# A shifted-window self attention in which each tile of 128 queries meets only the 128 keys of its own tile

## The chip, the cores and the metric

The kernel runs on all 8 NeuronCores of one Trainium2 chip, each on two of 16 images, without exchange between them. The metric is the device time of the slowest core in microseconds. The engines of a core: PE (TensorE, matmuls; PEld are its weight loads), DVE (VectorE), ACT (ScalarE), POOL (GpSimd), and SP (SyncE), which here issues all DMA. Each works through its own list in order and waits on semaphores of the others.

## What is computed

Four transformer blocks in a row on 256 tokens of 128 channels per image. The change lies in the self attention of the second block, which works in windows of 64 tokens, shifted by 32, with 16 heads of 8 channels:

```python
WIN, SHIFT = 64, 32
def _self_attn(h, w_qkv, b_qkv, w_so, b_so):
    B, L, _ = h.shape                                  # L = 256
    qkv = jnp.roll(h @ w_qkv + b_qkv, -SHIFT, axis=1)
    qkv = qkv.reshape(B, L // WIN, WIN, 3, H, D)
    q, k, v = (qkv[:, :, :, 0], qkv[:, :, :, 1], qkv[:, :, :, 2])
    scores = jnp.einsum('bnqhd,bnkhd->bnhqk', q, k) / jnp.sqrt(D)
    attn = jax.nn.softmax(scores, axis=-1)
    o = jnp.einsum('bnhqk,bnkhd->bnqhd', attn, v).reshape(B, L, C)
    return jnp.roll(o, SHIFT, axis=1) @ w_so + b_so
```

Around it: an evidence and expert block before; then a top-16 cross attention over 1601 context tokens, a gated MLP; a third block with a plain self attention over all 256 tokens, cross attention and MLP; a last cross attention.

## The kernel before

The program is a row of stages with a barrier of all engines between two: `evidence`, `experts`, `prepare` and `attention` for self1, then the same two for cross1, `mlp`, and so on. Line numbers are those of the kernel before, as in its profile.

`prepare` (L132) normalises the tokens, turns them to channels x tokens (L307), scales and shifts them on ACT (`copy`, L357), projects q, k and v, splits q and k into three bfloat16 parts, and writes them to DRAM (`q_parts`, `k_self`, `v_self`).

`attention` (L529) serves both self attentions and the three cross attentions. A step is one image b and one quad g of four heads; the two images have eight steps, step s = 4b + g. There are only four pairs of buffers `ks_self[g]`, `qs_self[g]`, one per quad, so image 1 needs each of them loaded anew. What is done for a step, with the names that `attention_order` gives to the events:

- `fill(s,i)`: PE, scores of one tile of 128 queries with all 256 keys for four heads (four matmuls of 256 columns, `fill`, L831). DVE takes their negative maximum (`tile`, L1041). There are two per step.
- `split(s)`: POOL splits the maxima into three bfloat16 parts (`split_shift`, L771 to L774).
- `shift(s)`: PE turns them (L838), ACT copies them (`copy_shift`, L944), and SP sends them by DMA into three rows of `qs_self[g]` (`send_shift`, L675), so that the next scores come out with the maximum taken off.
- `unit(s,u)`: PE, scores again but keys x queries (`unit_scores`, L848), 128 keys with 256 queries for two heads, four units per step; ACT takes the exponential (`exp_unit`, L962).
- `weigh(s,c)`: PE, the values weighed with 128 keys' exponentials (`weigh`, L868), four matmuls of 256 columns, into one PSUM tile for the step. c = 0 starts the sum, c = 1 ends it.
- `copy(s)`, `sum(s)`: ACT copies the result to SBUF (`copy_sums`, L971), PE turns it (`turn_sums`, L878), DVE divides by the sums of weights (`normalise`).
- `turn(b)`, `project(b)`: PE turns and projects an image's output, DVE adds it to `X` (L1090).

The windows are made by constant rows of `ks_self` and `qs_self`: -30000 is added to each score between two windows. All 256 x 256 scores are computed.

`attention_order` (L452) writes out one list of these events for all engines; each engine takes from it what is its own. The table `PACE` holds seven numbers per kind of attention: `lead`, by how many units the fills run ahead of the units, `lag` from the last fill of a step to its shift, and the units after which `weigh`, `copy`, `sum`, `turn` and `project` follow. For self attention they are (7, 2, 1, 1, 2, 3, 4) at four units per step.

The reload: where the list has `weigh(s,1)` of image 0, SP waits until that weighing is done and then issues three loads of k and one of q for the same quad of image 1 (`reload`, L678; `load_k` L433, `load_q` L438). Behind `weigh(1,1)` it first loads v of image 1 (L667) once POOL has padded the last quad of v of image 0. `send_shift` is issued by SP too, in the order of the list. The first fill of a step waits for both loads of its quad:

```python
if i == 0:
    pe.wait_ge(k_loaded[g], k_before + b * K_LOADS + K_LOADS)
    pe.wait_ge(q_loaded[g], q_before + b * 16 + 16)
```

## Time and profile before

| | us |
|---|---|
| three runs | 1273.69, 1290.55, 1295.48 (median 1290.55) |
| profiled execution, span of the slowest core | 1286.7 |
| `prepare` of self1 | 213.4 to 232.7 |
| `attention` of self1 | 232.67 to 293.09 |
| PE, DVE, ACT busy in the whole span | 956.1, 782.9, 686.6 |

Times in the rows below are us from the span's start on the slowest core. In a timeline row stand the start, the duration, engine, line, operation, out<-in, form and count, and in brackets the idle time before it with what ended it; a row of several instructions runs from the first start to the last end. Matmuls overlap, so what a group of them costs is better read from its start to the start of the next. `PEclk` is the granted clock of TensorE as a share of 2.4 GHz; its two levels are 1.2 and 2.4 GHz.

### The profile page before, as it was taken

How to read it: one execution, taken by the hardware profiler on the slowest of the kernel's cores; microseconds unless marked ns; L12 is line 12 of the kernel's file. 1: busy time of each engine (PE TensorE's matmuls, PEld its weight loads, DVE VectorE, ACT ScalarE, POOL GpSimd, SP SyncE). 2: the span in 40 equal slices, each digit the busy share in tenths (PEclk: the TensorE clock that was granted, in tenths of full speed). 3: DMA queues.
4: the chain of work that ended last, by engine and by line, in shares of the span. 5: the costliest groups of instructions: out<-in, count | busy, mean ns of one | idle time of the engine just before them, and what ended most of it. 6: DMA issues, size and time to landing. Idle time of an engine off the chain costs nothing. (4 is left out here: it accounts for less than half of the span.)

```text
span 1286.7 us, 17648 instructions; the slowest of 8 cores (1264.7 to 1286.7 us)
## 1 busy us (share of the span) xinstructions
PE 956.1 (74%) x6414; PEld 473.1 (37%) x6414; DVE 782.9 (61%) x1214; ACT 686.6 (53%) x1280; POOL 153.2 (12%) x380
## 2 busy tenths in 40 slices
PE   6546897583666776767667864849999975899997
PEld 5334775231443222223222242412444433244443
DVE  3444202432667999999999023529877712887770
ACT  0333122351545676666666942533887873387776
POOL 4010010111654000000000001101000000100000
PEclk9967865575667899898999975867999987799999
DMA  3797500303894012011101113111141221114100
GB/s 90 168 159 196 110 3 15 104 25 98 125 136 81 1 34 60 6 29 35 29 1 30 29 32 99 43 42 41 36 94 36 59 59 41 41 35 94 35 2 9
DMA packets 75211, 76.05 MB, mean 59 GB/s; under 512 B 10215, under 2 KB 66679, under 8 KB 72983
## 3 DMA queue, kind: packets, MB, share of 16 engines
q1 hardware_dynamic: 75126, 74.93, 26.9%
q8 instruction: 51, 0.84, 0.3%
q14 instruction: 34, 0.28, 0.1%
HBM read 51.62 MB, written 23.09 MB: 58 GB/s over the span
## 5 line engine op out<-in xcount | busy, mean ns | idle before, releaser
L962 ACT ACTIVATE cross_probs<-cross_st_ps,cross_exp_bias 128x512 f32<-128x512 f32 (+1 forms) x624 | 409.3, 695 | 62.4 <-PE cross_st_ps L848 60.9
L1041 DVE TENSOR_REDUCE cross_partial<-cross_s_ps 128x1 f32<-128x512 f32 (+1 forms) x416 | 259.1, 664 | 65.0 <-PE cross_s_ps L831 63.3
L831 PE MATMUL cross_s_ps<-ks_cross,qs_cross 128*128 128x512 bf16 (+1 forms) x768 | 232.5, 371 | 86.7 <-DVE cross_rest L1031 59.1
L848 PE MATMUL cross_st_ps<-qs_cross,ks_cross 128*128 128x256 bf16 (+1 forms) x1248 | 241.1, 281 | 12.7 <-ACT cross_probs L962 6.5
L868 PE MATMUL cross_pv_ps<-cross_probs,cross_v_pad 128*32 128x256 f32 (+1 forms) x2496 | 204.2, 400 | 14.4 <-issue 13.5
L950 ACT ACTIVATE cross_below<-cross_st_ps 128x512 bf16<-128x512 f32 (+1 forms) x208 | 127.4, 613 | 102.8 <-PE cross_st_ps L848 102.6
L848 PEld LDWEIGHTS cross_st_ps<-qs_cross,ks_cross 128*128 128x128 bf16 (+1 forms) x1248 | 108.8, 101 | 131.1 <-ACT cross_probs L962 52.8
L831 PEld LDWEIGHTS cross_s_ps<-ks_cross,qs_cross 128*128 128x128 bf16 x768 | 68.0, 102 | 228.9 <-DVE cross_partial L1041 81.8
L1027 DVE MAX8 cross_top_a<-cross_s_ps 128x8 f32<-128x1601 f32 x64 | 116.4, 1819 | 43.5 <-PE cross_s_ps L831 43.3
L1019 DVE MAX8 cross_top_b<-cross_rest 128x8 f32<-128x1601 f32 x64 | 116.3, 1819 | 0.0
L1031 DVE MATCH_REPLACE8 cross_rest<-cross_top_a,cross_s_ps 128x1601 f32<-128x1601 f32 x64 | 116.2, 1816 | 0.0
L857 PE MATMUL cross_st_ps<-cross_below,neg_ident_bf_sb 128*128 128x512 bf16 (+1 forms) x208 | 85.2, 410 | 13.0 <-ACT cross_below L950 10.2
L868 PEld LDWEIGHTS cross_pv_ps<-cross_probs,cross_v_pad 128*32 128x32 f32 (+1 forms) x2496 | 50.6, 109 | 84.5 <-issue 68.6
L1041 DVE TENSOR_REDUCE self_stat<-self_s_ps 128x4 f32<-128x1024 f32 x32 | 39.0, 1224 | 45.3 <-PE self_s_ps L831 45.3
L962 ACT ACTIVATE self_probs<-self_st_ps,self_exp_bias 128x512 f32<-128x512 f32 x64 | 43.3, 683 | 34.8 <-PE self_st_ps L848 34.2
L1070 DVE RECIPROCAL cross_inv<-cross_st_ps 128x8 f32<-128x8 f32 x24 | 4.7, 198 | 83.0 <-PE cross_st_ps L878 83.0
L771 POOL CAST cross_shift_parts<-cross_stat 128x8 bf16<-128x8 f32 x24 | 4.5, 190 | 412.6 <-DVE cross_stat L1058 215.1
L900 PE MATMUL cross_st_ps<-w_mod_sb,w_ctx_sb 128*128 128x256 f32 (+1 forms) x56 | 26.0, 559 | 34.2 <-DMA w_mod_sb<-ctx_turned 19.1
L980 ACT ACTIVATE w_first_sb<-cross_st_ps,cols_sb 128x256 bf16<-128x256 f32 (+1 forms) x28 | 12.7, 452 | 53.4 <-DMA k_cross<-w_first_sb 39.7
L831 PE MATMUL self_s_ps<-ks_self,qs_self 128*128 128x256 bf16 x128 | 25.5, 340 | 18.9 <-DMA ks_self<-k_self 18.9
L749 POOL COPY cross_v_pad<-cross_v_nat 128x384 f32<-128x384 f32 (+1 forms) x48 | 15.4, 354 | 181.5 <-PE cross_pv_ps L868 167.1
L857 PEld LDWEIGHTS cross_st_ps<-cross_below,neg_ident_bf_sb 128*128 128x128 bf16 (+1 forms) x208 | 21.3, 103 | 38.2 <-ACT cross_below L950 34.5
(264 smaller groups left out, 1052.5 us busy)
## 6 DMA issues: line engine op xcount, KB each, us to landing
ks_cross<-k_cross SPq DMA_DIRECT2D x72, 300.2 KB
cross_v_nat<-v_cross SPq DMA_DIRECT2D x6, 768.0 KB
k_cross<-w_first_sb SPq DMA_DIRECT2D x24, 192.0 KB
qs_cross<-q_parts SPq DMA_DIRECT2D x24, 150.0 KB, 6.9
q_parts<-cross_q_parts SPq DMA_DIRECT2D x18, 192.0 KB, 2.2
v_cross<-w_mod_sb SPq DMA_DIRECT2D x24, 128.0 KB
qs_self<-q_parts SPq DMA_DIRECT2D x16, 150.0 KB, 2.7
k_cross<-ctx_parts SPq DMA_DIRECT2D x6, 384.0 KB, 7.8
```

Of the source, the lines that this page charges most:

```text
L749: last = pool.tensor_copy(v_pad[g % 2][0:p, c0:c1, :, 0:D], v_heads[0:p, c0:c1, HQ * g:HQ * g + HQ, :])
L831: last = pe.matmul(s_ps[:, at:at + c1 - c0], qs[g][:, h, qt * 128:qt * 128 + 128], ks[g][:, h, c0:c1], start=True, stop=True)
L848: last = pe.matmul(bank("unit", s, u)[0:size[c], i * nq * 128:(i + 1) * nq * 128], ks[g][:, h, c * 128:c * 128 + size[c]], qs[g][:, h, q0 ...
L857: pe.matmul(bank("unit", s, u)[0:n, :], neg_ident[:, 0:n], below[:, at_unit % 3, :], start=False, stop=True, skip_group_check=True).then_i ...
L868: last = pe.matmul(pv_ps[32 * h:32 * h + 32, 0:nq * 128], v_pad[g % 2][0:size[c], c, h, :], probs[0:size[c], (s * NCH + c) % P_RING, h * n ...
L900: pe.matmul(bank("side", j)[:, 0:n], w_k, side_in[j % SIDE][:, 0:n], start=True, stop=True)
L950: act.activation(below[0:n, at_unit % 3, :], bank("unit", s, u)[0:n, :], ACT.Relu, scale=-1e20).then_inc(below_ready, 1)
L962: act.activation(probs[0:n, at_chunk % P_RING, p0:p0 + BANK], bank("unit", s, u)[0:n, :], ACT.Exp, bias=exp_bias[0:n, :]).then_inc(p_ready, 1)
L1019: dve.max(top_b[:, s % 2, i, :], rest[:, at_fill % 2, :]).then_inc(top_b_ready, 1)
L1027: dve.max(top_a[:, s % 2, i, :], s_ps[:, 0:nk]).then_inc(top_a_ready, 1)
L1031: dve.match_replace(rest[:, at_fill % 2, :], top_a[:, s % 2, i, :], s_ps[:, 0:nk], -3e38).then_inc(s_free, 1)
L1041: dve.tensor_reduce(out, s_ps[:, at:at + k * width].rearrange("p (k n) -> p k n", k=k), AX.X, ALU.max, negate=True).then_inc(s_free, 1)
```

## The change

The first self attention (`windowed=True`) works on tokens in the order 32, 33, ..., 255, 0, ..., 31, so that each window lies within one tile of 128 tokens:

- `prepare` writes the normalised tokens in that order (`roll=SHIFT`): the copy on ACT is two instructions, of 224 and of 32 columns.
- A fill is four matmuls of 128 columns (one tile of queries, the keys of the same tile), and the maximum is taken over 128 keys. There are still two per step.
- A unit is one tile of 128 keys with the 128 queries of the same tile for all four heads: two units per step in place of four.
- A weighing has 128 columns; each tile is started and ended by its own.
- The copy of the sums turns the order back: two instructions, of 32 and of 224 columns.
- The scores take one PSUM bank per slot, three slots; four banks are left for the rest (before: two slots of two banks, and three).
- The constant rows still part the two windows in each tile; their table loses its shift.
- `PACE` has a row of its own, (5, 2, 1, 1, 2, 3, 4), counted in units of which there are now two per step.

```diff
+        "window": (5, 2, 1, 1, 2, 3, 4)}
...
-                            ins = act.activation(turned[s][u % 2][:, 0:rows], turned_ps[s][:, 0:rows], ACT.Identity,
-                                                 bias=sh, scale=sc)
+                            for a, z, at in [(roll, rows, 0)] + ([(0, roll, rows - roll)] if roll else []):
+                                ins = act.activation(turned[s][u % 2][:, at:at + z - a], turned_ps[s][:, a:z], ACT.Identity,
+                                                     bias=sh, scale=sc)
...
-    SLOT, SLOTS = (4 * BANK, 1) if topk else (BANK, 3) if cross else (2 * BANK, 2)
+    SLOT, SLOTS = (4 * BANK, 1) if topk else (BANK, 3) if cross or windowed else (2 * BANK, 2)
...
+        if windowed:
+            return [[(h * nq + qt, qt * 128, qt * 128 + 128, h * 128) for h in range(HQ)] for qt in range(nq)]
...
+        if windowed:
+            return [(c, tuple(range(HQ))) for c in range(NCH)]
...
+                    q_start, width = (c * 128, 128) if windowed else (q0 * 128, nq * 128)
                     for i, h in enumerate(heads):
-                        last = pe.matmul(bank("unit", s, u)[0:size[c], i * nq * 128:(i + 1) * nq * 128],
-                                         ks[g][:, h, c * 128:c * 128 + size[c]], qs[g][:, h, q0 * 128:(q0 + nq) * 128],
+                        last = pe.matmul(bank("unit", s, u)[0:size[c], i * width:(i + 1) * width],
+                                         ks[g][:, h, c * 128:c * 128 + size[c]], qs[g][:, h, q_start:q_start + width],
                                          start=(i == 0), stop=not topk, skip_group_check=True)
...
+                    q_start, width = (c * 128, 128) if windowed else (0, nq * 128)
                     for h in range(HQ):
-                        last = pe.matmul(pv_ps[32 * h:32 * h + 32, 0:nq * 128], v_pad[g % 2][0:size[c], c, h, :],
-                                         probs[0:size[c], (s * NCH + c) % P_RING, h * nq * 128:(h + 1) * nq * 128],
-                                         start=(c == 0), stop=(c == NCH - 1))
+                        last = pe.matmul(pv_ps[32 * h:32 * h + 32, q_start:q_start + width], v_pad[g % 2][0:size[c], c, h, :],
+                                         probs[0:size[c], (s * NCH + c) % P_RING, h * width:(h + 1) * width],
+                                         start=(windowed or c == 0), stop=(windowed or c == NCH - 1))
...
+                    if windowed:
+                        act.activation(o_t[:, 0:SHIFT], pv_ps[:, T - SHIFT:T], ACT.Copy)
+                        act.activation(o_t[:, SHIFT:T], pv_ps[:, 0:T - SHIFT], ACT.Copy).then_inc(o_copied, 1)
...
-    window = (np.arange(T) - SHIFT) % T // WINDOW
+    window = np.arange(T) // WINDOW
```

What `attention_order` makes of it at three places. First PE, around the first fill of image 1, which reads `ks_self0` a second time. Before, from the end of step 0's weighing (`self1_v_pad0`) on:

```order
L868 MATMUL self1_pv_ps<-self1_probs,self1_v_pad0 32x256 x4
L831 MATMUL self1_s_ps<-ks_self3,qs_self3 128x256 x4
L848 MATMUL self1_st_ps<-qs_self1,ks_self1 128x256 x2
L838 MATMUL self1_st_ps<-ident_bf_sb,self1_shift_parts 24x128
L848 MATMUL self1_st_ps<-qs_self1,ks_self1 128x256 x2
L878 MATMUL self1_st_ps<-ident_f_sb,self1_o_t 128x128 x2
L868 MATMUL self1_pv_ps<-self1_probs,self1_v_pad1 32x256 x4
L831 MATMUL self1_s_ps<-ks_self3,qs_self3 128x256 x4
L848 MATMUL self1_st_ps<-qs_self1,ks_self1 128x256 x2
L848 MATMUL self1_st_ps<-qs_self2,ks_self2 128x256 x2
L868 MATMUL self1_pv_ps<-self1_probs,self1_v_pad1 32x256 x4
L831 MATMUL self1_s_ps<-ks_self0,qs_self0 128x256 x4
```

And in the changed program, from the same `weigh(0,1)` to `weigh(1,1)` and the fill behind it:

```order
L877 MATMUL self1_pv_ps<-self1_probs,self1_v_pad0 32x128 x4
L838 MATMUL self1_s_ps<-ks_self0,qs_self0 128x128 x4
L856 MATMUL self1_st_ps<-qs_self1,ks_self1 128x128 x4
L887 MATMUL self1_st_ps<-ident_f_sb,self1_o_t 128x128 x2
L877 MATMUL self1_pv_ps<-self1_probs,self1_v_pad1 32x128 x4
L838 MATMUL self1_s_ps<-ks_self0,qs_self0 128x128 x4
L856 MATMUL self1_st_ps<-qs_self2,ks_self2 128x128 x4
L845 MATMUL self1_st_ps<-ident_bf_sb,self1_shift_parts 24x128
L877 MATMUL self1_pv_ps<-self1_probs,self1_v_pad1 32x128 x4
L838 MATMUL self1_s_ps<-ks_self1,qs_self1 128x128 x4
```

The fill that reads `ks_self0` anew stood eleven rows behind the weighing that frees it; now it is the next row, and the same holds for `ks_self1` behind `weigh(1,1)`.

Second SP, from the first shift on (`shift_rows` are the sends of shifts, loads of `ks_self0` the first reload). Before:

```order
L675 DMA qs_self0<-self1_shift_rows0 3x8x128
L675 DMA qs_self1<-self1_shift_rows1 3x8x128
L433 DMA ks_self0<-k_self 24x1024 x3
L438 DMA qs_self0<-q_parts 75x1024
L675 DMA qs_self2<-self1_shift_rows0 3x8x128
L667 DMA self1_v_nat<-v_self 128x2x128
L433 DMA ks_self1<-k_self 24x1024 x3
```

In the changed program:

```order
L682 DMA qs_self0<-self1_shift_rows0 3x8x128
L682 DMA qs_self1<-self1_shift_rows1 3x8x128
L682 DMA qs_self2<-self1_shift_rows0 3x8x128
L435 DMA ks_self0<-k_self 24x1024 x3
L440 DMA qs_self0<-q_parts 75x1024
L682 DMA qs_self3<-self1_shift_rows1 3x8x128
L674 DMA self1_v_nat<-v_self 128x2x128
L435 DMA ks_self1<-k_self 24x1024 x3
```

One more shift now goes out ahead of the first reload, and each later reload stands behind the shift that stood behind it.

Third ACT, in the middle of the stage, in the changed program (`probs` are exponentials, `o_t` the two copies of the sums):

```order
L971 ACTIVATE self1_probs<-self1_st_ps,self1_exp_bias 128x512 x2
L953 ACTIVATE self1_shift_rows1<-self1_st_ps 24x128
L981 ACTIVATE self1_o_t<-self1_pv_ps 128x32
L982 ACTIVATE self1_o_t<-self1_pv_ps 128x224
L971 ACTIVATE self1_probs<-self1_st_ps,self1_exp_bias 128x512 x2
L953 ACTIVATE self1_shift_rows0<-self1_st_ps 24x128
```

A step had four exponentials there, with the shift's copy behind the second or third; now it has two, and the copy comes behind the second of a pair, the first unit of the next step.

## Rows read from the trace of the kernel before

**Rows 1.** The page's first line: span and cores

```profile
span 1286.7 us, 17648 instructions; the slowest of 8 cores (1264.7 to 1286.7 us)
```

**Rows 2.** Stretches: length; busy us PE, PEld, DVE, ACT, POOL; PEclk, DMA share, GB/s

```profile
232.67:293.10 60.43, 47.00 (x300) 20.93 (x300) 25.54 (x40) 26.80 (x50) 8.37 (x43) 0.69 0.14 41
...
248.40:271.40 23.00, 19.50 (x142) 9.15 (x140) 11.86 (x17) 12.48 (x24) 4.08 (x21) 0.81 0.21 61
...
271.40:275.20 3.80, 3.68 (x20) 1.42 (x19) 2.14 (x4) 1.71 (x4) 0.24 (x1) 0.53 0.00 0
```

**Rows 3.** Timeline, head of the first self attention: POOL, SP, PE, ACT

```profile
237.36 0.41 POOL L749 COPY self_v_pad<-self_v_nat 128x64 f32<-128x64 f32 x2 [4.10 <-DMA self_v_nat<-v_self]
...
239.38 5.57 SPq L675 DMA_DIRECT2D qs_self<-self_shift_rows  x2
...
241.45 0.61 PE L848 MATMUL self_st_ps<-qs_self,ks_self 128*128 128x256 bf16 x2 [1.43 <-DMA qs_self<-self_shift_rows]
...
242.10 0.69 ACT L962 ACTIVATE self_probs<-self_st_ps,self_exp_bias 128x512 f32<-128x512 f32 x1 [2.74 <-PE self_st_ps L848]
```

**Rows 4.** Timeline, PE at the lower clock: weigh, fill, unit; sum

```profile
244.21 1.08 PE L868 MATMUL self_pv_ps<-self_probs,self_v_pad 128*32 128x256 f32 x8
...
245.22 1.03 PE L831 MATMUL self_s_ps<-ks_self,qs_self 128*128 128x256 bf16 x4
...
246.05 1.06 PE L848 MATMUL self_st_ps<-qs_self,ks_self 128*128 128x256 bf16 x4
...
274.70 0.57 PE L878 MATMUL self_st_ps<-ident_f_sb,self_o_t 128*128 128x128 f32 x2
```

**Rows 5.** Timeline, PE at the higher clock: sum, weigh, fill, unit; ACT

```profile
250.04 0.46 PE L878 MATMUL self_st_ps<-ident_f_sb,self_o_t 128*128 128x128 f32 x2 [0.33 <-ACT self_probs L962]
...
250.42 0.74 PE L868 MATMUL self_pv_ps<-self_probs,self_v_pad 128*32 128x256 f32 x8
...
251.09 0.70 PE L831 MATMUL self_s_ps<-ks_self,qs_self 128*128 128x256 bf16 x4
...
251.62 0.43 PE L848 MATMUL self_st_ps<-qs_self,ks_self 128*128 128x256 bf16 x2
...
252.09 1.48 ACT L962 ACTIVATE self_probs<-self_st_ps,self_exp_bias 128x512 f32<-128x512 f32 x2 [1.48 <-PE self_st_ps L848]
```

**Rows 6.** Timeline, one reload and one shift: loads, exponential, copy, send

```profile
259.88 1.22 SPq L433 DMA_DIRECT2D ks_self<-k_self  x3
...
260.75 0.69 ACT L962 ACTIVATE self_probs<-self_st_ps,self_exp_bias 128x512 f32<-128x512 f32 x1 [0.48 <-PE self_st_ps L848]
...
261.14 0.42 SPq L438 DMA_DIRECT2D qs_self<-q_parts  x1
...
261.34 0.25 ACT L944 ACTIVATE self_shift_rows<-self_st_ps 24x128 bf16<-24x128 bf16 x1
...
261.61 0.72 SPq L675 DMA_DIRECT2D qs_self<-self_shift_rows  x1
```

**Rows 7.** DMA issues of 247 to 262 us; then all sixteen loads of qs_self

```profile
qs_self<-q_parts SPq DMA_DIRECT2D x3, 150.0 KB, 2.4
...
DMA to landing us min/median/max: 2.2/2.7/3.5
```

**Rows 8.** Timeline: fill(4,0), fill(7,0), the last sum, the last addition to X

```profile
253.50 0.70 PE L831 MATMUL self_s_ps<-ks_self,qs_self 128*128 128x256 bf16 x4
...
272.37 1.03 PE L831 MATMUL self_s_ps<-ks_self,qs_self 128*128 128x256 bf16 x4
...
287.09 0.49 PE L878 MATMUL self_st_ps<-ident_f_sb,self_o_t 128*128 128x128 f32 x2 [0.51 <-ACT self_o_t L971]
...
292.67 0.42 DVE L1090 TENSOR_TENSOR X<-X,self_gated 128x256 f32<-128x256 f32 x1
```

**Rows 9.** Timeline, ACT: an ACTIVATE of one column; a copy of the sums

```profile
233.96 0.20 ACT L937 ACTIVATE self_warm<-self_exp_bias 128x1 f32<-128x1 f32 x1
...
248.35 0.38 ACT L971 ACTIVATE self_o_t<-self_pv_ps 128x256 f32<-128x256 f32 x1 [0.36 <-PE self_pv_ps L868]
```

More of the change, by code:

```diff
@@ L30 @@
 ROW_END = ROW_MASK + NWIN
-PACE = {"topk": (34, 8, 5, 6, 8, 11, 14), "cross": (34, 3, 3, 4, 6, 8, 10), "self": (7, 2, 1, 1, 2, 3, 4)}
+PACE = {"topk": (34, 8, 5, 6, 8, 11, 14), "cross": (34, 3, 3, 4, 6, 8, 10), "self": (7, 2, 1, 1, 2, 3, 4),
+        "window": (5, 2, 1, 1, 2, 3, 4)}
 QUADS_AHEAD = 1
@@ L132, in prepare @@
 def prepare(nc, tag, X, items, columns, eps, raw_outs, norm_outs, norm_cols, w, bias_col, bias_rows, ident, weights_ready,
-            ctx_dram=None, turned_dram=None, load_ahead=None, load_first=None):
+            ctx_dram=None, turned_dram=None, load_ahead=None, load_first=None, roll=0):
     NI = len(items)
@@ L526, in attention_order, with attention @@
     return order
-def attention(nc, tag, X, q_parts, k_parts, v_rows, nk, w_sb, bias_row, gate, shared, store, next_k=None, topk=False, side=()):
+def attention(nc, tag, X, q_parts, k_parts, v_rows, nk, w_sb, bias_row, gate, shared, store, next_k=None, topk=False, side=(), windowed=False):
     NCH = (nk + 127) // 128
@@ L567, in attention @@
     units = [units_of(nq) for _, _, _, nq in steps]
-    order = attention_order(steps, [len(f) for f in fills], units, PACE["topk" if topk else "cross" if cross else "self"],
+    order = attention_order(steps, [len(f) for f in fills], units,
+                            PACE["topk" if topk else "cross" if cross else "window" if windowed else "self"],
                             len(side), topk)
@@ L970, in copy_sums @@
                         act.wait_ge(norm_ready, s)
-                    act.activation(o_t[:, 0:nq * 128], pv_ps[:, 0:nq * 128], ACT.Copy).then_inc(o_copied, 1)
+                    if windowed:
+                        act.activation(o_t[:, 0:SHIFT], pv_ps[:, T - SHIFT:T], ACT.Copy)
+                        act.activation(o_t[:, SHIFT:T], pv_ps[:, 0:T - SHIFT], ACT.Copy).then_inc(o_copied, 1)
+                    else:
+                        act.activation(o_t[:, 0:nq * 128], pv_ps[:, 0:nq * 128], ACT.Copy).then_inc(o_copied, 1)
                 def copy_side(j):
@@ L1871, in network, with self_attention @@
                     shared, nx, ev, ready("first"), load_windows, clear_self)
-        def self_attention(tag, n, mod_cols, gate):
+        def self_attention(tag, n, mod_cols, gate, windowed):
             before = (int(n) - 1) * B * 16
@@ L1881, in self_attention @@
                     [("split_q", scale, q_parts), ("split", 1.0, k_self), ("rows", 1.0, v_self)], mod_cols,
-                    w["qkv" + n], cols["qkv" + n], v_rows["qkv" + n], shared["ident_f"], ready("rest"), load_first=load_first)
+                    w["qkv" + n], cols["qkv" + n], v_rows["qkv" + n], shared["ident_f"], ready("rest"), load_first=load_first,
+                    roll=SHIFT if windowed else 0)
             attention(nc, tag, X, q_parts, k_self, v_self, T, w["so" + n][:, 0, :], rows["so" + n][:, 0, :], gate, shared,
-                      {**store_self, "k_before": before * PARTS, "q_before": before})
+                      {**store_self, "k_before": before * PARTS, "q_before": before}, windowed=windowed)
         def cross_attention(tag, n, mod_cols, eps, gate, topk=False, side=()):
@@ L1896, in cross_attention @@
                       k_cross[kv + 1] if kv < 2 else None, topk, side)
-        self_attention("self1", "1", MSA, gates[:, 0, :])
+        self_attention("self1", "1", MSA, gates[:, 0, :], True)
         cross_attention("cross1", "1", MCA, 1e-6, gates[:, 1, :], True, context_items(1, ctx_turned) + context_items(2, ctx_normed))
@@ L1905, in network @@
         store_self["rows_before"] = 2 * QUADS * 16
-        self_attention("self2", "2", SA2, gates[:, 3, :])
+        self_attention("self2", "2", SA2, gates[:, 3, :], False)
         cross_attention("cross2", "2", None, 1e-6, None)
```

## Prediction

> **What bounds the kernel now.** The page comes first: one execution spans 1286.7 us on the slowest core [rows 1]. The median of the three times is 1290.55 us, so 3.85 us lie around the span if the profiled execution is taken as that median; all sums below are made against 1286.7 + 3.85. The three times lie 22 us apart (1273.69 to 1295.48), and about 2% is what a measurement of this kernel can tell from no change.
>
> Next the table by stretches and the timeline, for the first self attention alone. It runs from 232.67 to 293.09 us: 60.4 us [rows 2], under 5% of the span. That is the ceiling of any gain, and the parts that no width touches (loads at its head, projection at its tail) are a good part of it. In its middle, from 248.4 to 271.4 us, PE is busy 19.5 of 23.0 us [rows 2]: there it is matmul time that counts, and the reader is to see that the reload of the keys and queries of the second image causes no wait. In the old program, fill(4,0), the first that needs reloaded keys, starts at 253.50 us [rows 8], the end of a run of matmuls; the reload was sent a whole step earlier.
>
> The head is bound by something else: POOL waits 4.10 us for v to land before it pads it, and only then splits the shifts of step 0; these go out by DMA at 239.38 us, and PE starts unit(0,0) at 241.45 us, 2.07 us later [rows 3].
>
> **What is cheaper.** Fills and units keep their four 128-partition operands but read 128 columns where they read 256. I price a group by its start to the next group's start, at both clocks. A fill of four matmuls took 0.83 us at the lower clock (245.22 to 246.05) [rows 4] and 0.53 us at the higher (251.09 to 251.62) [rows 5]. If the column part halves with the clock, it is 0.60 at the lower clock and 0.23 is fixed; half the columns then cost 0.53 low, 0.38 high. A unit is now four such matmuls too. The weighing of values went from 1.01 low (244.21 to 245.22) [rows 4] and 0.67 high (250.42 to 251.09) [rows 5] by the same split to 0.67 low, 0.50 high; to its end (1.08 and 0.74 now) to 0.74 low, 0.57 high. The turn of the sums stays: 0.57 low [rows 4], 0.38 high [rows 5]. ACT loses half of its exponentials and DVE half of each reduction; neither engine bounds the middle, where ACT is busy 12.48 and DVE 11.86 of 23.0 us [rows 2]. The rings in PSUM grow from two to three slots of scores and from three to four banks for the rest, which can only take waits away, and the constant rows change their values, not their size: nothing for either.
>
> **What is added.** The split copies add one short ACTIVATE each. One of a single column took 0.20 us [rows 9], which I take as the price of the second piece. In `prepare` it stands twice on the path to q, k and v: +0.4 us. In the attention the copy of the sums goes from 0.38 us [rows 9] to about 0.6 us.
>
> **What moves.** This decides. With two units to a step and a lead of five units, fills run 2.5 steps ahead instead of 1.75. So fill(4,0), and likewise fill(5,0), fill(6,0) and fill(7,0), come right behind the weighing that frees their buffers, as the order of PE shows. SP waits for that weighing before it issues the reload, and PE, which runs in order, waits for the reload before it does anything else: units, weighing and shifts of the steps in flight are queued behind. Further, SP now has one more shift to send ahead of the reload.
>
> The loop thus closed, from one such fill to the next:
> - fill, unit, sum, weigh, fill on PE: 0.53 + 0.53 + 0.57 + 0.67 + 0.53 = 2.83 us low; 2.02 us high.
> - From the unit behind them to its exponential 0.65 us low (241.45 to 242.10) [rows 3], 0.47 us high (251.62 to 252.09) [rows 5].
> - The exponential, then the copy of the shift behind it on ACT: 0.58 + 0.25 us, then 0.02 us to the send on SP [rows 6].
> - The send holds SP 0.72 us [rows 6], 0.76 with the gap; three loads of k take 1.26 us until the load of q starts (259.88 to 261.14) [rows 6].
> - The load of q lands after 2.4 us in the median of this stretch [rows 7], 0.05 us more to PE.
>
> Sum: 8.81 us low, 7.82 us high. Low, PE works for 2.83 us, a unit, the turn of a shift and a weighing to its end in it, and has nothing to do for the other 4.4 us or so.
>
> **The sum.** Three stretches.
> 1. To fill(4,0). unit(0,0) stays at 241.45 us, as the landing of v sets it. The send of shift 1 and its landing put unit(1,0) 0.65 + 0.58 + 0.25 + 0.02 + 2.07 = 3.57 us later, at 245.02. Its exponential, shift copy and send, the reload and its landing take 0.65 + 0.58 + 0.25 + 0.02 + 0.76 + 1.26 + 2.4 + 0.05 = 5.97: fill(4,0) at 251.0 us, against 253.50 [rows 8]: -2.5 us.
> 2. fill(4,0) to fill(7,0): three loops, and 0.45 us once for the load of v that SP issues in between. 26.9 us low, 23.9 high, against 18.87 us now (253.50 to 272.37) [rows 8]: +8.0 or +5.0 us.
> 3. fill(7,0) to the end. No load is left, but unit(6,0) and unit(7,0) each wait for the shift sent one unit before: low 2.83 + 2 x 3.57 = 10.0 us to unit(7,0) (the projection of image 0 fills the last of these waits). Then a unit and three rounds in a row of sum, two weighings, copy: 0.53 + 3 x (0.57 + 0.67 + 0.74 + 0.6 + 0.1) = 8.6. From the last sum to the end the kernel needs 6.0 us as now (287.09 to 293.09) [rows 8]. 24.6 us low, 21.6 high by the same steps, against 20.7 us now: +3.9 or +0.9 us.
>
> With +0.4 for `prepare`: +9.8 us if PE stays at the lower clock, +3.8 us at the higher.
>
> **Which clock.** The granted clock was 0.81 from 248.4 to 271.4 us, where PE had short waits only, and 0.53 (the lower level, 1.2 GHz, nearly throughout) from 271.4 to 275.2 us although PE was busy 3.68 of 3.80 us there [rows 2]; what ran just before were the small matmuls of the projection. So rows show a fall even without a wait. The loop above has a wait of 4.4 us in each 8.8. I take a value nearer to the low end: **+8.0 us, 1298.5 us**.
>
> The Trainium skill, page "TensorE: Matmul & The Clock Gate", section "HAM oscillation — how this bites in real kernels", says that bursts of matmuls with a wait for DMA between them start each burst at the lower clock. By that rule alone the sum would be +9.8 us; by the 0.81 of the middle it would be +3.8. No row before the change has such waits in the middle of this stage, so the trace does not settle it.
>
> **The rivals.**
> - *The loads are hidden anyway* (ends on the other side). If the reload were there in time, a step would cost PE about 4.0 us low (two fills, two units, sum, two weighings), or at the higher clock the 3.39 us of the shift's round trip. Six steps from unit(1,0), then 14.6 (low) or 12.8 us from unit(7,0) to the end: the end at about 283.3 or 278.5 us with the 0.4, some 12 us earlier: 1278.5 us. For it speaks that a fill needs little else. Against it: the order leaves nothing between the weighing and the fill but the wait, and a load needs 2.2 us at the very least [rows 7]. The sign turns only where each of the four waits is 2.0 us shorter than I have it.
> - *The clock holds*: same waits, +3.8 us, 1294.3 us.
> - *The loads land late*: q in 3.5 us, its slowest [rows 7], in place of 2.4, four times, at the lower clock: +9.8 + 4.4 = +14.2, 1304.8 us. For it: the reload now shares the queues with a shift and a load of v; against it: less is in flight in the middle than at the head, where the slow one was.
> - *The change does nothing to the time* (within 2 us): the stage's saving and its waits cancel. It needs waits 1.5 to 2.5 us shorter, about the higher clock with faster landing: 1290.5 us.
>
> **Chances.** Forecast (clock mostly low) 50%, clock holds 20%, loads late 15%, cancel 7%, hidden 8%. The forecast's own range is 1294 to 1302 us. From the cases alone the range would run from 1290 to 1305; the times shown lie 22 us apart for one and the same kernel, so a median of a few runs moves by some 8 us either way, and the range is 1284 to 1311. No case reaches 2% (26 us): faster 0.02, same 0.94, slower 0.04, where the tails are that spread and the late loads together.
>
> **What would show it.** In the table of waits, PE at the line of the fills waits for the loads of ks_self or qs_self four times in this stage for over 3 us each, 16 to 19 us in all; now there is none in its middle. Timeline: fill(4,0) near 251 us after the head, the next ones 8 to 9 us apart; the send of a shift directly ahead of each reload on SP. The stage is 64 to 70 us long. Busy time of ACT in the stage falls by about 9 us (16 exponentials of 0.69 us less [rows 6], 10 short copies more) from 26.80 us [rows 2], that of PE too, and neither brings anything. The stage's granted clock falls below its 0.69 [rows 2]. I am wrong if the fills do not wait (then hidden, the stage near 48 us), if they wait under 2.5 us, or if the time moves outside of this stage, where nothing was edited.

## Result and profile after

The changed kernel took 1289.11 us (median of four runs, 1285.86 to 1297.75). The kernel before got a fourth run beside it, of 1272.38 us; its median is now 1282.12 us, and by the two medians the change costs 7.0 us. Over the runs in the faster of the two states that a program on all 8 cores shows, the ratio is 1.0135 with a 95% interval of 1.007 to 1.020, about 17 us slower where 8.0 had been forecast. A later repetition gave 1.0112 (1.0079 to 1.0144), 14 us. Both intervals lie above 1, and neither goes past the 2% named in the prediction: the change makes the kernel slower, by 0.7 to 2.0%.

The time itself lies in the stated range of 1284 to 1311 us, but below the forecast's own 1294 to 1302. That says little, since the base of the sum, 1290.55 us, was a median of three runs that lie 22 us apart.

The place is the forecast one. First line of the page after, to be held against [rows 1]:

```profile
span 1284.1 us, 17640 instructions; the slowest of 8 cores (1274.5 to 1284.1 us)
```

Table by stretches of the kernel after, slowest core (columns as in [rows 2]): the whole attention stage, from fill(4,0) to the last wait, and the rounds at its end.

```profile
218.03:285.11 67.08, 35.56 (x300) 22.13 (x300) 16.91 (x40) 16.61 (x42) 8.36 (x43) 0.58 0.14 37
236.51:262.36 25.85, 10.50 (x105) 6.77 (x106) 5.45 (x12) 5.50 (x15) 2.87 (x15) 0.63 0.14 42
...
275.95:285.11 9.16, 6.04 (x30) 3.45 (x30) 2.19 (x8) 0.89 (x4) 0.00 (x0) 0.50 0.00 0
```

The stage grew from 60.4 to 67.1 us while its work shrank: PE is busy 11.4 us less than in [rows 2], ACT 10.2 us less. The middle, where PE had been busy 85% of the time, is now busy 41%. The granted clock of the middle, 0.63, is a mean of two things: 0.50 to 0.51 while PE works behind a wait, and up to 0.79 in a wait, where PE does nothing:

```profile
245.65:248.57 2.92, 2.92 (x27) 2.01 (x27) 1.45 (x4) 0.69 (x1) 0.00 (x0) 0.50 0.00 0
253.96:256.89 2.93, 2.93 (x28) 2.02 (x29) 1.45 (x4) 0.69 (x1) 0.00 (x0) 0.51 0.00 0
257.40:262.39 4.99, 0.00 (x1) 0.03 (x1) 0.00 (x0) 0.73 (x4) 0.87 (x5) 0.79 0.21 63
```

Table of PE's waits in this stage (line, what it waited for: us in all, times, longest):

```profile
PE self_s_ps L838 <- DMA ks_self<-k_self: 30.8, 6, 8.2
PE self_st_ps L856 <- DMA qs_self<-self_shift_rows: 3.8, 4, 1.3
```

The four fills in the timeline (columns as in the rows before the prediction), with one whole loop between the last two:

```profile
236.51 0.58 PE L838 MATMUL self_s_ps<-ks_self,qs_self 128*128 128x128 bf16 x4 [4.72 <-DMA ks_self<-k_self]
...
245.65 0.58 PE L838 MATMUL self_s_ps<-ks_self,qs_self 128*128 128x128 bf16 x4 [5.63 <-DMA ks_self<-k_self]
...
253.96 0.58 PE L838 MATMUL self_s_ps<-ks_self,qs_self 128*128 128x128 bf16 x4 [4.68 <-DMA ks_self<-k_self]
254.34 0.63 PE L856 MATMUL self_st_ps<-qs_self,ks_self 128*128 128x128 bf16 x4
...
254.76 0.63 PE L887 MATMUL self_st_ps<-ident_f_sb,self_o_t 128*128 128x128 f32 x2
...
255.33 0.66 PE L877 MATMUL self_pv_ps<-self_probs,self_v_pad 128*32 128x128 f32 x8
...
255.91 0.61 PE L838 MATMUL self_s_ps<-ks_self,qs_self 128*128 128x128 bf16 x4
...
256.31 0.63 PE L856 MATMUL self_st_ps<-qs_self,ks_self 128*128 128x128 bf16 x4
...
256.99 0.69 ACT L971 ACTIVATE self_probs<-self_st_ps,self_exp_bias 128x512 f32<-128x512 f32 x1 [1.29 <-PE self_st_ps L856]
...
257.57 0.25 ACT L953 ACTIVATE self_shift_rows<-self_st_ps 24x128 bf16<-24x128 bf16 x1
...
257.85 0.72 SPq L682 DMA_DIRECT2D qs_self<-self_shift_rows  x1
...
258.61 1.25 SPq L435 DMA_DIRECT2D ks_self<-k_self  x3
259.91 0.37 SPq L440 DMA_DIRECT2D qs_self<-q_parts  x1
...
262.39 0.59 PE L838 MATMUL self_s_ps<-ks_self,qs_self 128*128 128x128 bf16 x4 [5.07 <-DMA ks_self<-k_self]
```

fill(4,0), (5,0), (6,0) and (7,0) wait 4.72, 5.63, 4.68 and 5.07 us, 20.1 in all (the other 10.7 of the 30.8 are the first loads at the head). From 253.96 on one loop can be followed: PE works its way to the unit at 256.31, then exponential, copy of the shift, send, three loads of k, the load of q, and 2.48 us later the next fill. The waits carry the name of `ks_self`, but a fill waits for k and q, and q is issued last. The table of DMA issues from 232 to 263 us gives the median time from the issue of q to its landing; it leaves under 0.2 us to the fill:

```profile
qs_self<-q_parts SPq DMA_DIRECT2D x4, 150.0 KB, 2.3
```

The eight cores say more than the slowest alone. The stage lasted 54.3 to 60.4 us on them before, at granted clocks of 0.88 to 0.69; after, 66.2 to 69.2 us at 0.50 to 0.60. Mean over the cores, us:

| | to fill(4,0) | to fill(7,0) | to the end | stage |
|---|---|---|---|---|
| before | 20.4 | 18.1 | 19.2 | 57.6 |
| after | 18.4 | 26.2 | 22.9 | 67.5 |
| after, repetition | 18.7 | 26.2 | 22.4 | 67.3 |

### The profile page after: what moved, and what is told of

Read it like the earlier page. It is cut to its first block and busy times, and to the rows that moved or that the text cites. A ratio compares the mean times of both kernels' runs of the same rounds, so it can differ in the third digit from the quotient of the medians.

```text
span 1284.1 us, 17640 instructions; the slowest of 8 cores (1274.5 to 1284.1 us)
## 1 busy us (share of the span) xinstructions
PE 936.5 (73%) x6414; PEld 464.9 (36%) x6414; DVE 774.4 (60%) x1214; ACT 677.4 (53%) x1274; POOL 153.2 (12%) x380
## 5 line engine op out<-in xcount | busy, mean ns | idle before, releaser
L971 ACT ACTIVATE cross_probs<-cross_st_ps,cross_exp_bias 128x512 f32<-128x512 f32 (+1 forms) x624 | 408.7, 694 | 61.8 <-PE cross_st_ps L856 60.1
L838 PE MATMUL cross_s_ps<-ks_cross,qs_cross 128*128 128x512 bf16 (+1 forms) x768 | 237.0, 377 | 81.7 <-DVE cross_rest L1044 57.9
L856 PE MATMUL cross_st_ps<-qs_cross,ks_cross 128*128 128x256 bf16 (+1 forms) x1248 | 241.1, 281 | 10.7 <-ACT cross_probs L971 6.5
L865 PE MATMUL cross_st_ps<-cross_below,neg_ident_bf_sb 128*128 128x512 bf16 (+1 forms) x208 | 85.2, 410 | 13.2 <-ACT cross_below L959 10.2
L1054 DVE TENSOR_REDUCE self_stat<-self_s_ps 128x4 f32<-128x512 f32 (+1 forms) x32 | 30.3, 957 | 61.4 <-PE self_s_ps L838 61.4
L971 ACT ACTIVATE self_probs<-self_st_ps,self_exp_bias 128x512 f32<-128x512 f32 x48 | 32.7, 684 | 50.9 <-PE self_st_ps L856 50.5
L838 PE MATMUL self_s_ps<-ks_self,qs_self 128*128 128x128 bf16 (+1 forms) x128 | 21.2, 316 | 40.9 <-DMA ks_self<-k_self 40.8
L756 POOL COPY cross_v_pad<-cross_v_nat 128x384 f32<-128x384 f32 (+1 forms) x48 | 15.4, 354 | 181.7 <-PE cross_pv_ps L877 167.6
```

The costliest lines, as they stand in the source:

```text
L756: last = pool.tensor_copy(v_pad[g % 2][0:p, c0:c1, :, 0:D], v_heads[0:p, c0:c1, HQ * g:HQ * g + HQ, :])
L838: last = pe.matmul(s_ps[:, at:at + c1 - c0], qs[g][:, h, qt * 128:qt * 128 + 128], ks[g][:, h, c0:c1], start=True, stop=True)
L856: last = pe.matmul(bank("unit", s, u)[0:size[c], i * width:(i + 1) * width], ks[g][:, h, c * 128:c * 128 + size[c]], qs[g][:, h, q_start:q ...
L865: pe.matmul(bank("unit", s, u)[0:n, :], neg_ident[:, 0:n], below[:, at_unit % 3, :], start=False, stop=True, skip_group_check=True).then_i ...
L971: act.activation(probs[0:n, at_chunk % P_RING, p0:p0 + BANK], bank("unit", s, u)[0:n, :], ACT.Exp, bias=exp_bias[0:n, :]).then_inc(p_ready, 1)
L1054: dve.tensor_reduce(out, s_ps[:, at:at + k * width].rearrange("p (k n) -> p k n", k=k), AX.X, ALU.max, negate=True).then_inc(s_free, 1)
```

## The experiments

The stage, on eight cores of one profiled execution, is the finer measure, since whole times of one kernel scatter by 1 to 2 per cent. "Span" is the mean over the cores, averaged over the runs that enter a ratio, against that of the kernel before on the same chip. The stage of the kernel before was profiled in one execution, at the start, and all stages are held against that.

| kernel | stage, mean (range) us | span | time ratio |
|---|---|---|---|
| before | 57.6 (54.3 to 60.4) | | 1 |
| changed, second time | 67.3 (64.4 to 69.4) | +14.7 | 1.0112 |
| changed, preparation unsplit | 67.3 (65.9 to 70.6) | +9.8 | |
| own buffers | 46.7 (44.9 to 48.3) | -13.0 | 0.989 |
| reload at the unit | 52.0 (49.3 to 56.2) | -7.7 | |
| lead 4 | 59.8 (57.8 to 61.5) | -2.1 | |
| before, lead 10 | 74.2 (71.2 to 78.7) | +7.3 | |
| dummies in the waits | 63.9 (60.1 to 67.9) | +6.8 | |
| lead 3 | 63.8 (62.1 to 65.5) | +9.4 | |
| reload at the unit, lead 4 | 45.6 (43.3 to 47.2) | -9.0 | 0.994 |
| own buffers, lead 6 | 40.4 (37.2 to 44.3) | -16.7 | 0.986 |
| wide, own buffers, lead 12 | 58.2 (54.6 to 60.7) | +0.3 | |

**Own buffers.** The second set lies in weights that are no longer used; its loads go out behind the first four sends of shifts. Left out below are the edits that make PE and SP use the second set; its matmuls read 79 rows in place of 128, and a fill stays at 0.40 us from start to start.

```diff
                         send_shift(*at)
+                        if windowed and at[0] < QUADS:
+                            load_k(sp, store, k_parts, 1, at[0], QUADS + at[0])
+                            load_q(sp, store, q_parts, 1, at[0], QUADS + at[0])
...
-                            reload(b + 1, g)
+                            if not windowed:
+                                reload(b + 1, g)
...
```

> Image 1 has its own four pairs of key and query buffers, filled ahead; the order of PE is that of the changed kernel, word for word, and only the reload's wait is gone. Theory (the four waits for the reload are the whole loss): the 20 us of PE waits before fill(4,0), (5,0), (6,0), (7,0) fall under 2 us; a step is then bound by the round trip of the shift or by PE, 3.4 to 4.0 us; first attention stage 47 to 52 us where the changed kernel has 67.1 us; time about 1.2% under the changed kernel. Rival A (the lower clock is what costs, the waits only move): PE waits at the units for the shift grow by over 8 us, stage 57 to 62 us. Rival B (the split copies, the barrier or other stages carry the loss): stage under 52 us, but the time within 0.3% of the changed kernel.

Measured: 46.7 us, just under the expected 47 to 52 and 20.8 less than the changed kernel, as much as its four waits; ratio to the kernel before 0.989 (0.985 to 0.993), which is 2.2 to 2.4% under the changed kernel where 1.2% had been expected. PE's waits on the slowest core:

```profile
PE self_s_ps L851 <- DMA ks_self<-k_self: 12.0, 3, 9.7
PE self_st_ps L869 <- DMA w_first_sb<-self_shift_rows: 2.2, 3, 1.6
PE self_st_ps L869 <- DMA qs_self<-self_shift_rows: 1.7, 3, 0.8
```

Only the head's loads are left, and the waits for the shift (in `qs_self` and, for image 1, in `w_first_sb`) stay at 3.9 us in all. With the order of the work unchanged the wait accounts for the whole loss and more; rivals A and B fall. The clock did not come back with it: on this core PE worked 10.4 of 11.2 us, without a wait for a load of k or q, and the granted clock stood at 0.50:

```profile
243.31:254.50 11.19, 10.37 (x101) 6.51 (x97) 4.90 (x10) 5.18 (x16) 2.69 (x14) 0.50 0.34 87
```

**Reload at the unit.** Keys and queries are last read by the unit, not by the weighing.

```diff
+                    elif windowed and what == "unit" and at[1] == NCH - 1 and at[0] < QUADS:
+                        sp.wait_ge(st_ready, units_before[at[0]] + NCH)
+                        load_k(sp, store, k_parts, 1, at[0])
+                        load_q(sp, store, q_parts, 1, at[0])
...
-                            reload(b + 1, g)
+                            if not windowed:
+                                reload(b + 1, g)
```

> Buffers shared as in the changed kernel, but SP issues the reload as soon as the last unit that reads the pair is through, not when its weighing is. Theory: between that unit and the fill PE has sum, two weighings, a fill, a unit, about 3 us, and the reload needs 1.7 us of issue and 2.3 us to land: waits of about 1 us in place of 5, loops of 5 to 5.5 us in place of 8.6; stage 51 to 56 us. Rival (the loads and not their place set it, because queues are shared with the shifts): loops stay above 7 us, stage over 62 us.

Timeline, two of its fills on the slowest core, and the load of q between them:

```profile
245.29 0.58 PE L843 MATMUL self_s_ps<-ks_self,qs_self 128*128 128x128 bf16 x4 [2.49 <-DMA ks_self<-k_self]
...
247.59 0.42 SPq L440 DMA_DIRECT2D qs_self<-q_parts  x1
...
250.78 0.59 PE L843 MATMUL self_s_ps<-ks_self,qs_self 128*128 128x128 bf16 x4 [1.87 <-DMA ks_self<-k_self]
```

Loops of 5.5 us on this core, stage 52.0 in the mean: as expected. The waits are 2 rather than 1 us on this core, because 3.2 us passed from the issue of q to the fill where I had put 2.3.

**Lead 4, and the kernel before with lead 10.** First two numbers of the changed kernel, then one of the kernel before, in this stage alone.

```diff
-        "window": (5, 2, 1, 1, 2, 3, 4)}
+        "window": (4, 1, 1, 1, 2, 3, 4)}
```

> Only two numbers of the pace: fills run 4 units ahead (two steps) in place of 5, the shift one unit after the last fill. fill(4,0) then stands behind fill, unit, sum and weighing after the weighing that frees its buffers. Theory: the loop loses the work that now stands ahead of the wait: unit to exponential 0.65, exponential and copy 0.83, send 0.74, k 1.26, q 2.4, a fill and a unit: 6.5 us in place of 8.6; three loops and a step more at the end: stage 60 to 64 us. Rival (the lead is not the cause, the round trip is what any order waits for): 66 us or more.

```diff
-"self": (7, 2, 1, 1, 2, 3, 4)}
+"self": (7, 2, 1, 1, 2, 3, 4), "ahead": (10, 2, 1, 1, 2, 3, 4)}
...
-    order = attention_order(steps, [len(f) for f in fills], units, PACE["topk" if topk else "cross" if cross else "self"],
+    order = attention_order(steps, [len(f) for f in fills], units, PACE["topk" if topk else "cross" if cross else "ahead" if tag == "self1" else "self"],
```

> The kernel before at full width, with fills 10 units (2.5 steps) ahead in the first self attention in place of 7: the distance in steps of the changed kernel. fill(4,0) then stands behind one unit and a sum after the weighing that frees its buffers. Theory (the distance between weighing and fill makes the waits): four waits for the reload of about 2.6 us each, stage 64 to 70 us against 60.4 us. Rival (narrow work, not the distance, takes the cover away): waits under 1 us each, stage 57 to 62 us.

The four fills of the kernel with lead 4, in the timeline of its slowest core:

```profile
246.60 0.58 PE L838 MATMUL self_s_ps<-ks_self,qs_self 128*128 128x128 bf16 x4 [2.76 <-DMA ks_self<-k_self]
...
253.63 0.59 PE L838 MATMUL self_s_ps<-ks_self,qs_self 128*128 128x128 bf16 x4 [3.40 <-DMA ks_self<-k_self]
...
260.21 0.44 PE L838 MATMUL self_s_ps<-ks_self,qs_self 128*128 128x128 bf16 x4 [2.98 <-DMA ks_self<-k_self]
...
266.85 0.42 PE L838 MATMUL self_s_ps<-ks_self,qs_self 128*128 128x128 bf16 x4 [3.15 <-DMA ks_self<-k_self]
```

The same four of the kernel before with lead 10:

```profile
237.80 1.01 PE L831 MATMUL self_s_ps<-ks_self,qs_self 128*128 128x256 bf16 x4 [3.11 <-DMA ks_self<-k_self]
...
248.84 1.01 PE L831 MATMUL self_s_ps<-ks_self,qs_self 128*128 128x256 bf16 x4 [5.64 <-DMA ks_self<-k_self]
...
258.74 1.01 PE L831 MATMUL self_s_ps<-ks_self,qs_self 128*128 128x256 bf16 x4 [3.62 <-DMA ks_self<-k_self]
...
268.43 1.01 PE L831 MATMUL self_s_ps<-ks_self,qs_self 128*128 128x256 bf16 x4 [3.35 <-DMA ks_self<-k_self]
```

Lead 4 takes the loop from 8.6 to 6.8 us (three loops in 20.25 us) and the stage to 59.8 us, just under the expected 60 to 64. The kernel before, otherwise untouched, gets four such waits from its lead alone and becomes the slowest of all, 74.2 us where 64 to 70 had been expected; I had put 2.6 us to each wait, and 3.1 to 5.6 stood there. So the distance makes the waits, with wide work or narrow. They are not its whole loss of 16.6 us: 5.3 us of it lie behind fill(7,0) (24.4 us to the end against 19.2), and I did not look for their cause.

**Lead 3.**

```diff
-        "window": (5, 2, 1, 1, 2, 3, 4)}
+        "window": (3, 2, 1, 1, 2, 3, 4)}
```

> Only two numbers of the pace of the changed kernel: fills 3 units (1.5 steps) ahead in place of 5. fill(4,0) then stands a whole step behind the weighing that frees its buffers, and the shift of a step only one fill ahead of the unit that needs it. Theory (each lead trades one wait for the other): waits for the reload under 0.5 us, but seven waits of the units for the shift of 2.5 to 3 us each; steps of 6.0 to 6.4 us, stage 62 to 68 us, no better than lead 4 (59.8 us mean). Rival (only the reload ever bound): stage 52 to 57 us.

PE's waits in its stage, slowest core:

```profile
PE self_st_ps L856 <- DMA qs_self<-self_shift_rows: 18.0, 8, 3.1
PE self_s_ps L838 <- DMA ks_self<-k_self: 12.4, 2, 10.3
```

63.8 us, as expected. No fill of image 1 waits any more, and the first unit of each of the eight steps waits for its shift instead, 18.0 us in all. With shared buffers and the reload behind the weighing the lead can be too long and too short at once.

**Reload at the unit with lead 4; own buffers with lead 6.** The two cures carried further, the first by the edits of two experiments above, the second by one row:

```diff
-        "window": (5, 2, 1, 1, 2, 3, 4)}
+        "window": (6, 1, 1, 1, 2, 3, 4)}
```

> Reload issued behind the last unit that reads the pair, and the pace of lead 4, the shift one unit after the last fill; buffers still shared. Theory: between that unit and the fill PE has four weighings or fills more, 4.3 us with a unit's wait in it, against 1.7 us of issue and 2.3 us of landing: waits for the reload under 0.7 us, steps of 3.5 to 4.2 us by PE and the shift's round trip; stage 47 to 51 us, as with own buffers (46.7 us mean); time 0.8 to 1.4% under the kernel before. Rival (the two partial cures do not add): stage 52 us or more.

> Own buffers for image 1 and fills 6 units ahead, the shift one unit after the last fill, which sends it two steps ahead of its unit. Theory: with no reload to wait for, a longer lead only takes the shift's round trip off the path: no wait for the shift behind the head, steps by PE alone (4.0 us at the lower clock, 2.9 at the higher), and a tail with one round of sums less: stage 41 to 45 us against 46.7 us (mean) of the own buffers with lead 5; time 1.1 to 1.7% under the kernel before. Rival (PE at the lower clock already binds): stage 45 to 47.5 us.

Table by stretches, reload at the unit with lead 4, slowest core: the stage and its middle.

```profile
226.22:273.01 46.79, 31.16 (x300) 18.79 (x300) 16.97 (x40) 16.12 (x42) 8.58 (x43) 0.68 0.23 54
241.00:258.00 17.00, 11.72 (x156) 7.23 (x155) 7.60 (x18) 8.68 (x24) 4.82 (x24) 0.98 0.28 66
```

The same of the own buffers with lead 6:

```profile
231.37:274.86 43.49, 31.46 (x300) 19.74 (x300) 16.90 (x40) 17.32 (x42) 8.50 (x43) 0.66 0.20 57
243.09:257.46 14.37, 12.31 (x161) 7.49 (x162) 7.96 (x17) 8.88 (x23) 4.77 (x24) 0.86 0.26 77
```

Its largest waits of PE in the stage:

```profile
PE self_s_ps L851 <- DMA ks_self<-k_self: 10.3, 2, 8.4
PE self_st_ps L858 <- POOL self_shift_parts L793: 6.3, 7, 2.0
```

45.6 and 40.4 us, both a little under what was expected; ratios to the kernel before 0.994 (0.990 to 0.998) and 0.986 (0.980 to 0.993). The first ratio misses its expectation: 0.6% under the kernel before, not 0.8 to 1.4%. The second version has the shortest stage here; by its time it can't be told from own buffers with lead 5 (0.989). No wait for a shift's DMA is left among its largest; PE now waits 6.3 us for POOL to split the maxima. The version with the reload at the unit needs no second set of buffers, and edits only the place of the reload and two numbers.

**Wide, own buffers, lead 12.** The order of the version with the shortest stage, in the kernel before: own buffers as above, and (for this stage alone)

```diff
-"self": (7, 2, 1, 1, 2, 3, 4)}
+"self": (7, 2, 1, 1, 2, 3, 4), "ahead": (12, 2, 1, 1, 2, 3, 4)}
```

> The kernel before at full width with own buffers for image 1 and fills 12 units (three steps) ahead: the order of the 40 us kernel (own buffers, lead of three steps), but all 256 by 256 scores. Theory (the narrow matmuls are worth something only where no wait stands): no wait for the reload, steps by PE, 4.4 to 6.0 us as before; stage 52 to 57 us, so that width is worth 12 to 16 us against the 40.4 us. Rival (the order, not the width, gave the gain): stage under 48 us.

The stage in the table by stretches, slowest core, to be held against the 43.49 us of own buffers with lead 6:

```profile
223.74:284.39 60.65, 46.84 (x300) 21.89 (x300) 25.24 (x40) 27.49 (x50) 8.55 (x43) 0.67 0.17 41
```

58.2 us in the mean, just over the expected 52 to 57, and no better than the kernel before. So in this order the narrow work is worth about 18 us in this stage (58.2 against 40.4). On the slowest cores PE was busy 15.4 us less (46.84 and 31.46) at a like clock (0.67 and 0.66). The changed kernel got none of it.

**Dummies in the waits.**

```diff
+                    if windowed and b == 1 and i == 0:
+                        pe.wait_ge(s_free, at_fill - SLOTS + 1)
+                        for _ in range(44):
+                            pe.matmul(s_ps[:, at_fill % SLOTS * SLOT:at_fill % SLOTS * SLOT + 128], ident, ident, start=True, stop=True)
```

> The changed kernel with 44 matmuls of 128 columns on constants put ahead of the wait of fill(4,0), (5,0), (6,0) and (7,0), into the bank that the fill overwrites: about 4.2 us of work at the lower clock in each wait of 4.7 to 5.6 us; the waits themselves stay. Theory (the wait costs twice: its own time, and the clock that PE is granted behind it): the granted clock of the middle rises from 0.63 to over 0.8, and the loop of 8.4 to 9.1 us gets shorter by the 0.7 to 1.0 us that its PE work and the way to the exponential take less: stage 62 to 65 us against 67.1 us. Rival (the clock does not follow what PE does in the waits, or costs nothing there): clock near 0.6, stage 66.5 to 68.5 us.

Table by stretches, slowest core: the stage and its middle.

```profile
222.89:290.80 67.91, 47.28 (x476) 33.98 (x476) 16.73 (x40) 16.62 (x42) 8.33 (x43) 0.65 0.15 37
241.78:267.42 25.64, 16.81 (x238) 13.74 (x239) 5.26 (x12) 5.50 (x15) 2.87 (x15) 0.85 0.16 43
...
241.78:243.46 1.68, 1.68 (x28) 1.21 (x29) 1.16 (x4) 0.69 (x1) 0.00 (x0) 1.00 0.00 0
250.06:253.00 2.94, 2.94 (x28) 2.03 (x29) 1.46 (x4) 0.69 (x1) 0.00 (x0) 0.50 0.03 6
```

The clock of the middle rose from 0.63 to 0.85. What counts is the clock while PE works: behind the first and the third wait the same work now took 1.68 us at 1.00, in place of 2.92 at 0.50; behind the other two it stayed at 0.50 on this core. In the mean of the cores the three loops took 23.5 in place of 26.2 us and the end 21.6 in place of 22.9; the stage was 63.9 us, 3.5 shorter although PE did more. This core, the slowest, gained almost nothing in its loops, where its loads of q took 2.8 us to land in the median (2.3 in the changed kernel above). So the price of the clock is a mean with much spread.

**Preparation unsplit.**

```diff
-                    roll=SHIFT if windowed else 0)
+                    roll=0)
```

> The changed kernel, with the copy in its preparation stage undone to one instruction of 256 columns; this leaves out the shift of the token order by 32, so the windows lie elsewhere, and the work of the attention is the same. Theory (the split costs one short copy, twice, on the path): the preparation stage gets 0.4 to 0.7 us shorter than the changed kernel's 19.8 us (mean of the cores, 18.4 to 20.3 from core to core); the attention stays at 66 to 69 us. Rival (the copy hides behind PE or DVE): preparation unchanged within 0.2 us.

The copy in `prepare`, in the timeline of the changed kernel:

```profile
202.74 0.80 ACT L359 ACTIVATE self_qkv_turned_norm<-self_qkv_turned_norm,columns 128x224 f32<-128x224 f32 x2 [1.68 <-PE self_qkv_turned_norm L308]
```

And of this one:

```profile
208.29 0.56 ACT L359 ACTIVATE self_qkv_turned_norm<-self_qkv_turned_norm,columns 128x256 f32<-128x256 f32 x1 [1.68 <-PE self_qkv_turned_norm L308]
```

Two pieces cost 0.24 us more, and there are two copies: 0.5 us. The stage of `prepare` shrank from 19.8 to 18.8 us in the mean, more than expected, but the four kernels with the unsplit copy lie between 18.8 and 19.4, the nine with the split one between 19.7 and about 20.1; 0.5 to 0.7 us is what it is worth.

**The change again.** The same kernel measured again at a later time, no edit.

> The changed kernel once more, beside the kernel before on one chip. Theory (the time moves by the first attention stage and 0.5 us of its preparation alone): stage 66 to 69 us (mean of the cores 67 to 68) against 57 to 58 us, 10 us or 0.8% of the time; ratio 1.004 to 1.014. Rival (something outside this stage costs as much again): ratio of 1.014 or more.

67.3 us for the stage, ratio 1.0112 (1.0079 to 1.0144): 14 us, of which the stage (9.7) and `prepare` (0.7) explain 10.4. The interval reaches down to that. The rival's 1.014 is just inside it.

## Why the prediction was right, and where a size was off

- **The mechanism held.** The fills stand directly behind the weighing that frees their buffers, PE waits in order for the round trip, and beside 0.6 us in `prepare` nothing else of the edit shows. Four waits of over 3 us, loops of 9.1, 8.3 and 8.4 us, fill(4,0) 18.5 us behind the start of the stage (forecast 18.3), the send of a shift ahead of each reload, a stage of 67.1 us: each stands in the rows above. The waits were 20.1 us in all, just over the forecast 16 to 19. Own buffers show that the waits are the loss and lead 10 that the distance makes them.
- **Stretch 1**: -2.5 us forecast, -2.0 in the mean of the cores.
- **Stretch 2**: +8.0 us at the lower clock, +5.0 at the higher; +8.1 in the mean. The terms moved against each other: fill, unit, sum, weighing, fill took 0.38 + 0.42 + 0.57 + 0.58 + 0.40 = 2.35 us, not 2.83. The rest of the loop came out 0.1 us longer than forecast. So PE was free earlier and waited longer, 4.7 to 5.1 us and not 4.4 (5.6 where the load of v came first).
- **Stretch 3**: +3.9 or +0.9 forecast, +3.7 in the mean. The stretch itself took 22.9 us in the mean, where the sum for the lower clock has 24.6.
- **A term that was mis-sized is the clock.** The step "a value nearer to the low end: +8.0" put the middle between both clocks. But the 2.4 us of work behind each of the four waits ran at 0.50 on all eight cores, in this execution and in the repetition, and the whole stage fell to 0.50 to 0.60. The 0.81 of [rows 2], which pulled me up, belonged to PE with short waits. The Trainium skill (page "TensorE: Matmul & The Clock Gate", section "HAM oscillation — how this bites in real kernels") says that a wait for DMA makes the next burst of matmuls start at the lower clock. The trace agrees: 0.50 and 0.51 behind the waits, and 1.00 behind some of them once they were filled with matmuls.
- **Another is the price of narrow work.** I took 0.53 us as the price of a wide fill at the higher clock and kept 0.23 us of it as fixed. The rows below, of the kernel before, show that the clock there was a steady 0.81 (slowest core, first line), neither 1.2 nor 2.4 GHz. On core 2 (the other lines), at 1.00, a wide fill took 0.44 us (239.05 to 239.49). Split the same way, 0.83 and 0.44 leave 0.05 us fixed and 0.44 us for a narrow fill at the lower clock; 0.38 to 0.42 were measured.

```profile
251.09:251.62 0.53, 0.53 (x9) 0.44 (x6) 0.00 (x0) 0.00 (x0) 0.00 (x0) 0.81 0.53 160
...
236.00:243.00 7.00, 5.60 (x51) 2.58 (x51) 4.09 (x8) 4.03 (x8) 0.96 (x5) 1.00 0.29 81
239.05 0.61 PE L831 MATMUL self_s_ps<-ks_self,qs_self 128*128 128x256 bf16 x4
239.49 0.38 PE L848 MATMUL self_st_ps<-qs_self,ks_self 128*128 128x256 bf16 x2
```

- **The base was one core, and the fit is partly luck.** I held the stage against 60.4 us of the slowest core, itself at 0.69. Other cores of the same execution needed 54.3 us at 0.88, and the mean is 57.6. Against that one core the change is +6.7, against the mean +9.9. The sum for the lower clock, +9.8 with `prepare`, looks like the measured 9.9 + 0.6, but two errors of like size cancel in it: it puts the stage at 18.3 + 26.9 + 24.6 = 69.8 us, 2.3 more than the mean of 67.5, and its base is 2.8 us above the mean.
- **The rivals.** "The loads are hidden" would have meant a stage near 48 us; it came true only where an experiment hid them (46.7). "The clock holds" falls by the 0.50 behind every wait, "the loads land late" by the 2.3 us that q took to land in the median, and "the change does nothing" by the 14 to 17 us.
- **Small slips in the sums.** The terms of the loop add up to 8.80 and 7.81 us; the low end of the hidden rival comes to about 284.0 us, not 283.3; of the ten short copies two stand in `prepare`, not in this stage. None moves the forecast.
- **What stays open.** By the ratios the whole time rose by 14 to 17 us, the two edited stages by 10 to 11. The mean span over the cores does not say where the rest lies: it rose by 4.5 us between the first two profiles (1275.8 to 1280.3), by 14.7 in the repetition, and by 9.8 in the kernel with the unsplit preparation, which differs by one copy. Between the first two profiles the stages ahead of `prepare`, which the edit leaves alone, took 7 us less. In the table of experiments the mean span follows the stage to within 5 us mostly (own buffers -13.0 and -10.9, lead 6 -16.7 and -17.2) and misses by 9 for the kernel before with lead 10. Behind the stage the rest of the program took 993 us in the first profile, 994 in one execution of the changed kernel and 1004 in the other; the ten other kernels, wide and narrow, lie between 992 and 1000. I found nothing there that the change touches. Executions scatter by as much as is missing, so the 4 to 7 us may well be scatter, but that is not shown.

## What to carry to other kernels

When work is made narrower, count the distance between the work that frees a buffer and the work that needs it filled again in microseconds, not in steps: half the units in a step and a lead of more steps turned a free reload into a wait, and a gain that own buffers put at up to 17 us (57.6 to 40.4) into a loss of 10. Behind each of these waits PE worked at the lower clock, so cost the stretch behind a wait at that clock, and do not count on the higher one as soon as the wait is gone: with own buffers it stayed low on the slowest core for 11 us of nearly full work. Free a buffer behind its last reader (here the unit), not behind the step's last work, and price a stage on all cores, reading the granted clock of each row from which a price is taken.

## What had not been expected of the hardware

- Half the columns halved the time of a fill: 0.38 to 0.42 us from start to start at the lower clock, 0.83 before [rows 4], with the same four weight loads.
- Work that computes nothing shortened a stage: 44 matmuls in each of four waits raised the clock of the middle from 0.63 to 0.85 and took 3.5 us off its mean.
- In one and the same execution the cores ran one stage of the kernel before at granted clocks of 0.69 to 0.88, 60.4 to 54.3 us. In its middle the slowest core stood at a steady 0.81, core 2 at 1.00.
- At the end of the changed stage PE was busy 6.0 of 9.2 us and the clock stood at 0.50, the lower level throughout. The kernel with the reload at the unit and lead 4 held 0.98 in its middle with PE busy 11.7 of 17.0 us, about the same share; own buffers with lead 5 stood at 0.50 with PE busy 10.4 of 11.2 us.
